# Routing with an earlier logarithm and ranks taken on softplus, with the instruction order made anew

### What does this kernel compute?

```python
logits = jnp.einsum('btd,ed->bte', X, routing_W) + expert_bias
activation = jnp.sqrt(jax.nn.softplus(logits))
top_vals, top_idx = jax.lax.top_k(activation, K)      # K = 2 of E = 8
combine = jnp.sum(jax.nn.one_hot(top_idx, E) * top_vals[..., None], axis=-2)
...
hdn = jax.nn.silu(jnp.einsum('nd,edh->enh', Xf, rW1) + rb1[:, None, :])
y = jnp.einsum('enh,ehd->end', hdn, rW2) + rb2[:, None, :]
routed = jnp.einsum('ne,end->nd', cf, y).reshape(B, T, d)
return shared + routed
```

### Which lines change?

ScalarE's logarithm of the softplus is moved from behind the five bias additions of the expert layers to a place ahead of them. VectorE compares the softplus itself to rank the experts; before, it compared its square root, which GpSimd computes by a power. The root is awaited only by the last operation, which picks the two best values. The order table is made anew for all four engines. On TensorE the steps of stream a stand further ahead of those of P and b, and the filler steps F are gone. On ScalarE and VectorE some steps of stream b stand behind the first S steps where they stood ahead of them.

```diff
--- before.py
+++ after.py
@@ -67,23 +67,23 @@
 
 TURNS = {
     "PE": (
-        "L P2 L P L10 P L P4 L P L8 P L2 a L2 P L3 a L2 a3 L P L P7 L P2 L a L6 a L a2 L a b P3 b F P2 b P b "
-        "P2 a P a2 P a3 P F2 b F8 a2 b F3 b S b T b T S2 T3 S V b T b T2 b T2 b3 T2 S V T b T V b T2 S T2 V "
-        "T2 S T2 V T2 S T2 V T2 S T2 V T S T2 c T V T2 S T2 c V T2 S T2 V T c T S c T2 V T2 c T S V T2 c S T2 "
-        "c T V T c T2 c T2 S V T c T2 V T2 c V c d G c d G4 c G d G d2 G3 d3 c d c d G3 d c G8 d G2 d2 G3 d4 "
-        "G5 d G3 d2 G5 d G5 d19 "),
+        "L P2 L P L10 P L P4 L P L8 P L2 a L2 P L3 a L2 a3 L P L P7 L P2 L a L7 a P a2 L P a b P2 a P a2 b a3 "
+        "b P b P a P2 a P2 S T3 S T b T V T S T b T b S T2 V b T S T b V T b S T b5 T4 V T2 S b T2 b V T2 S "
+        "T2 V T2 S T2 V T2 S T c T V T2 S T2 c V T2 S T2 V T c T S c T2 V T c T S T V c T S T2 c T V T2 c T S "
+        "c T2 V T2 c T2 V T2 c d V c2 d G7 c d G d2 G3 d4 c d c G d G5 c G3 d G3 d2 G d4 G4 d G2 d2 G5 d G4 "
+        "d19 "),
     "DVE": (
-        "L19 a L a L a L5 a2 L a L a L a L2 a4 L2 a6 L a L a2 L a L a2 L a P a3 L a L3 a L a b a b a L2 a L P "
-        "a6 b2 P b a b a2 b P b4 a P a b a2 b a b3 P b a b P b a4 b7 a b a b a P a b2 a b3 a2 b5 S b S5 b S b "
-        "S b S3 b S b4 S b S b2 S2 b6 S b S3 b2 S4 V2 S12 c5 S4 V2 c2 S3 c S c6 S c S c2 S4 c2 S2 c S4 V c V "
-        "c S3 c S c4 S4 c5 d5 V2 d12 c3 d3 c2 d2 c d4 c3 d c4 d2 c d c d c3 d c5 d41 "),
+        "L19 a L a L a L5 a2 L a L a L a L2 a4 L2 a6 L a L a2 L a L a2 L a P a3 L a L3 a L a L a L a L b P a "
+        "b P a13 b2 a P b2 a b P a4 b4 a4 b a b P b4 a P a b2 P b S b S b2 S b S b4 S3 b S b4 S4 b4 S b S b S "
+        "b S b6 S3 b S b S2 b5 S b S b2 V b V S3 b S b S7 c S c4 S4 V2 c S c S3 c7 S2 c S c S c S2 c2 S2 c S4 "
+        "c V c V S3 c S c S4 c6 d c d3 c d V2 d12 c3 d c d c d c d7 c4 d c d c2 d2 c3 d c7 d41 "),
     "ACT": (
-        "L P2 L P3 L P3 a P L8 P L P a4 P a3 P2 L P5 L7 a L a4 L a3 P b P b2 P b3 P b P a b3 S b2 S T b2 T b "
-        "S3 T2 S T S3 T S2 T2 S T2 S4 T2 S T b T S2 T2 S T2 S2 T2 S2 T2 S T2 S2 T2 S2 T2 S2 T2 S T S2 T2 S T "
-        "S2 T2 S2 T2 S2 T2 S2 T2 S T c T S4 T2 S T2 S T S c4 S T2 S2 T2 S T S2 T S T2 S2 T2 S2 T2 S T S T2 c6 "
-        "d c d4 c2 d13 "),
+        "L P2 L P3 L P3 a P L8 P L P a4 P a3 P2 L P5 L8 a6 L P a3 P b3 P b a P b3 P S2 T S T S T S T S T S T "
+        "S T b T S2 b S b2 T2 S b2 T2 S b2 S b T2 S8 T2 S T2 S T2 b S T2 S2 T2 S T2 S2 T2 S2 T2 S T2 S2 T S T "
+        "S T2 S2 T2 S2 T2 S2 T2 S T c T S3 T2 S2 T2 c4 T S3 T S T2 S T S2 T2 S T S5 T2 S T2 S T4 c6 d c d4 c2 "
+        "d13 "),
     "POOL": (
-        "a L2 a2 b a2 b a b a2 b2 a2 b5 c3 d c d3 ")}
+        "a L2 a2 b a3 b a2 b a2 b7 c3 d c d3 ")}
 
 
 class Shifted:
@@ -536,13 +536,14 @@
                 act.wait_ge(sig("abs_ready"), h + 1)
                 s.activation(fr[2], fr[1], ACT.Exp, scale=-1.0).then_inc(sig("e_ready"), 1)
                 yield
+                act.wait_ge(sig("w_ready"), h + 1)
+                s.activation(fr[4], fr[3], ACT.Ln).then_inc(sig("ln_ready"), 1)
+                yield
                 hidden(4, B[0:H0, HTOK:], 1)
                 yield
                 for n in range(4):
                     hidden(n, A[:, HTOK * (n % 2):HTOK * (n % 2 + 1)], 2 + n // 2)
                     yield
-                act.wait_ge(sig("w_ready"), h + 1)
-                s.activation(fr[4], fr[3], ACT.Ln).then_inc(sig("ln_ready"), 1)
                 act.wait_ge(sig("hid_ready"), 5 * h + 5)
                 s.activation(hid4[h], hid4[h], ACT.Silu).then_inc(sig("silu_ready"), 1)
                 s.activation(hid[h][4][0:H0, :], hid[h][4][0:H0, :], ACT.Silu).then_inc(sig("silu_ready"), 1)
@@ -883,13 +884,13 @@
                 ch.join()
                 v.scalar_tensor_tensor(sp, logit, 0.0, t0, ALU.max, ALU.add).then_inc(sig("softplus_ready"), 1)
                 yield
-                dve.wait_ge(sig("act_ready"), h + 1)
+                dve.wait_ge(sig("softplus_ready"), h + 1)
 
                 pair = [P, HT, E0, E0]
                 f4 = [a.rearrange("p (t e j) -> p t e j", t=HT, e=E0) for a in (fc0, fc1)]
-                a_j, a_e = e3(av).unsqueeze(2).broadcast_to(pair), e3(av).unsqueeze(3).broadcast_to(pair)
-                ch.add(v.tensor_tensor(f4[0], a_j, a_e, ALU.is_gt))
-                ch.add(v.tensor_tensor(f4[1], a_j, a_e, ALU.is_equal))
+                s_j, s_e = e3(sp).unsqueeze(2).broadcast_to(pair), e3(sp).unsqueeze(3).broadcast_to(pair)
+                ch.add(v.tensor_tensor(f4[0], s_j, s_e, ALU.is_gt))
+                ch.add(v.tensor_tensor(f4[1], s_j, s_e, ALU.is_equal))
                 yield
                 ch.join()
                 before = wt("before").unsqueeze(1).broadcast_to([P, HT, E0 * E0])
@@ -903,6 +904,7 @@
                 ch.add(v.tensor_reduce(t1, fc0.rearrange("p (k j) -> p k j", j=E0), AX_X, ALU.add))
                 yield
                 ch.join()
+                dve.wait_ge(sig("act_ready"), h + 1)
                 v.scalar_tensor_tensor(cf, t1, 1.5, av, ALU.is_lt, ALU.mult).then_inc(sig("cf_ready"), 1)
                 yield
                 dve.wait_ge(sig("cfT_ps"), h + 1)
```

### What does the profiler show before the change?

One profiled execution on the slowest core, in us unless ns is written; L12 is line 12 of the kernel. 1 busy time (PEld: TensorE's weight loads), 2 busy tenths in 40 slices (PEclk: granted clock), 3 DMA queues, 4 the chain that ended last, 5 costly groups with the idle time before them and its releaser, 6 DMA issues.

```text
span 256.1 us, 5308 instructions
## 1 busy us (share of the span) xinstructions
PE 233.9 (91%) x2008; PEld 164.9 (64%) x2008; DVE 171.0 (67%) x491; ACT 145.5 (57%) x318; POOL 28.0 (11%) x47
## 2 busy tenths in 40 slices
PE   7899999999997999856999999999999969898996
PEld 5322885566955788424586765667686656888585
DVE  2374816999647986665646948986948858824672
ACT  2304551273666600299898999999997453162030
POOL 3100001010205102404003200010001111201000
PEclk9999999999999959996899999999999999999999
DMA  6999939200000001500007000000006999000001
GB/s 213 420 437 407 436 92 207 45 0 0 4 0 3 0 1 42 124 0 0 0 3 166 1 4 3 0 3 0 4 4 246 407 415 425 28 0 1 3 3 41
DMA packets 2904, 26.79 MB, mean 105 GB/s; under 512 B 448, under 2 KB 704, under 8 KB 1344
## 3 DMA queue, kind: packets, MB, share of 16 engines
q1 hardware_dynamic: 2880, 26.47, 28.7%
HBM read 26.20 MB, written 0.26 MB: 103 GB/s over the span
## 4 chain that ended last, share of the span: by engine, by line
PE 53%; DVE 17%; ACT 14%; issue 10%; DMA 2%; POOL 2%; SPq 0%; POOLq 0%; DVEq 0%; ACTq 0%
PE bank L1271 6%; PE bank L1395 6%; PE bank L1249 5%; ACT ctx_sb L557 4%; PE bank L1214 3%; PE bank L1381 3%; DVE ctx_sb L943 3%; ACT work_sb L568 3%; PE bank L1411 2%; DMA ctx_sb<-ctx 2%; PE bank L1354 2%; PE bank L1210 2%; PE bank L1337 2%; PE bank L1587 2%; PE bank L1578 1%
## 5 line engine op out<-in xcount | busy, mean ns | idle before, releaser
L943 DVE CUSTOM_DVE_ANT_0 ctx_sb<-bank,mask_sb 128x512 f32<-128x512 f32 x64 | 41.3, 686 | 14.3 <-PE bank L1381 12.2
L557 ACT ACTIVATE ctx_sb<-ctx_sb,small_sb 128x512 f32<-128x512 f32 x64 | 46.5, 737 | 3.4 <-DVE small_sb L943 3.4
L1395 PE MATMUL bank<-early_sb,ctx_sb 128*128 128x128 f32 x256 | 38.9, 287 | 3.7 <-ACT ctx_sb L557 2.7
L1395 PEld LDWEIGHTS bank<-early_sb,ctx_sb 128*128 128x128 f32 x256 | 28.8, 145 | 18.4 <-issue 11.2
L568 ACT COPY work_sb<-bank 128x512 f32<-128x512 f32 x64 | 35.3, 595 | 2.9 <-PE bank L1395 2.7
L378 POOL TENSOR_TENSOR rstd_sb<-veps_sb,minus_half_sb 128x2 f32<-128x2 f32 (+1 forms) x13 | 10.2, 783 | 158.7 <-DVE veps_sb L641 124.4
L1381 PE MATMUL bank<-k_sb,work_sb 32*128 32x512 f32 x128 | 19.2, 671 | 3.7 <-DVE small_sb L943 3.7
L476 ACT ACTIVATE k_sb<-bank,early_sb 128x512 f32<-128x512 f32 x12 | 8.2, 684 | 21.8 <-PE bank L1210 21.6
L1214 PEld LDWEIGHTS bank<-late_sb,ctx_sb 128*128 128x128 f32 x128 | 16.3, 200 | 4.7 <-issue 4.5
L1214 PE MATMUL bank<-late_sb,ctx_sb 128*128 128x128 f32 x128 | 17.6, 289 | 1.6 <-ACT k_sb L476 1.0
L704 DVE SCALAR_TENSOR_TENSOR work_sb<-bank,early_sb,work_sb 128x512 f32<-128x512 f32 x16 | 11.9, 747 | 9.4 <-PE bank L1249 8.9
(11 more groups left out here) (255 smaller groups left out, 394.1 us busy)
## 6 DMA issues: line engine op xcount, KB each, us to landing
k_sb<-moe_w SPq DMA_DIRECT2D x1, 4096.0 KB, 13.5
ctx_sb<-moe_w SPq DMA_DIRECT2D x1, 4096.0 KB, 17.3
ctx_sb<-ctx SPq DMA_DIRECT2D x3, 1024.0 KB, 15.2
late_sb<-late SPq DMA_DIRECT2D x1, 2895.0 KB, 21.3
mask_sb<-ctx_tok SPq DMA_DIRECT2D x1, 2048.0 KB, 13.2
v_sb<-ctx_tok SPq DMA_DIRECT2D x1, 2048.0 KB, 28.2
mask_sb<-mask SPq DMA_DIRECT2D x4, 512.0 KB, 9.2
mask_sb<-mask SPq DMA_DIRECT2D x8, 256.0 KB, 4.6
```

The lines of the kernel that those rows point to most:

```text
L557: s.activation(sc[u % NSC], sc[u % NSC], ACT.Exp, bias=smin[:, u:u + 1], scale=-1.0, accum_out=rsum[:, u:u + 1]).then_inc(sig("p1_ready"), 1)
L943: v.tensor_tensor_reduce(sc[u % NSC], bank[SB[u % GROUPS]][:, :], mask[:, KEYS * b:KEYS * (b + 1)], MASK_BIG, 3e38, ALU.add, ALU.min, smin ...
L1395: last = nc.tensor.transpose(bank[TB[u % 2]][:, P * k:P * (k + 1)], sc[u % NSC][:, P * k:P * (k + 1)], wt("ident"))
```

### How fast was the old version?

| | before |
|---|---|
| time, us | 260.14 (259.68 to 260.6) |
| profiled execution, us | 258.14, its span 256.1 |
| granted TensorE clock, mean | 0.973 |
| busy, us: PE / DVE / ACT / POOL | 233.9 / 171.0 / 145.5 / 28.0 |
| chain that ended last, share | PE 53%, DVE 17%, ACT 14%, issue 10% |

### What happened to the run time?

The edit saved 3.9% of the run time.

The changed kernel takes 249.64 us (median of 11 runs, 248.45 to 253.58) against 260.62 us (median of 10 runs, 257.8 to 262.79) for the kernel before: ratio 0.9611, 95% interval 0.9563 to 0.9658, so 9 to 11 us faster. The predicted range, 248.5 to 258.5 us around 253, holds it. The ratio compares the fast executions of each kernel alone, so it is not the quotient of the medians.

The account below looks back on a forecast made before the run. The change was to move the masked attention, bound by ScalarE once running and held until then by half 0's queries: 260.1 - 10 (earlier start) + 4 + 1 (given back) - 2 (table changes) = 253.1 us, range 248.5 to 258.5.

Parts of the forecast that it names:

- The kernel waits for half 0's queries ahead of the attention: Ahead of the masked attention: ScalarE all but stands still until first scores at 105.98, waiting for half 0's queries behind routing.
- Coefficients at 78, about 7 us earlier: Half 0's routing: early logarithm, root beside the ranks and new order bring the coefficients from 85.03 to 78.
- 3 us from the logarithm: Half 0's routing: the logarithm moves into ScalarE's free time ahead of the biases, about 3 us earlier.
- 2.9 from the root: Half 0's routing: the root runs beside the ranks instead of ahead of them, 2.9 us.
- First scores at 96, bounded by TensorE's work from 80 to 106: Start of masked attention: some 18 us of TensorE work bound the gain; first scores at about 96, 10 us earlier.
- About 4 us given back on ScalarE by half 1's recurrence: Masked attention: half 1's recurrence falls into the stretch where ScalarE is full, costing about 4 us.
- 1 for ScalarE's waits on VectorE: Masked attention: VectorE, 19.41 of 25 us busy, takes half 1's recurrence too, costing about 1 us in waits.
- 2 for table changes spared: Masked attention: half 1's exponentials need no table change beside those of attention, so about 2 us come back.
- The low-clock stretch "may move", counted as nothing: The stretch at a granted clock of 0.66 may move; nothing was counted for it.
- The way to the other side: Half 1's queries missing after half 0's 32 units; ScalarE stalls 10 us or more, about 264; slower by over 2%: 0.06.

### Why was the prediction right?

**The main cause.** The kernel is faster because the masked attention starts 11.0 us earlier (first exponential at 97.3 instead of 108.3 us; 11.7 if the later start of the profiled execution after is taken off), and neither half of the change does that alone: the new order tables with the old routing took 263.3 us, slower than the 260.6 of before, the new routing in the old order 258.4, and both together 249.6. The routing edits can make half 0's coefficients early, and only the new order lets the engines use that.

**The kernel waits for half 0's queries ahead of the attention: right.** ScalarE was nearly empty from 88 to 106 us before (1.63 us busy) and is busy for 10.95 us there after, from 97.3 on with the attention. In eight kernels that mix the old and new order and routing, the first exponential moved between 97.3 and 109.3 us, while the stretch from it to the last accumulator read kept to 90 to 94.5 us and the rest to 57 to 60: the time follows that start to within a few us.

**Coefficients at 78, about 7 us earlier: right.** They came at 78.16 instead of 85.03, although half 0's routing began 1.6 us later in the profiled execution after (72.46 against 70.90; 0.9 by the new order, 0.7 by that execution's later start). But the prediction added the gains up (3 us from the logarithm, 2.9 from the root, the rest from the order), and they don't add. With the old order the logarithm was 4 us earlier and the coefficients only 0.8 us, because VectorE's fixed sequence had a step of half 1 ahead that was itself waiting for 3.33 us. With the new order, taking back half 0's early logarithm alone cost 4.9 us in the coefficients, counted from the start of the routing, and 10.8 us in the time; taking back the ranks on softplus alone cost 2.0 us in half 0's coefficients, counted the same way, and 7.6 us in the time.

**First scores at 96, bounded by TensorE's work from 80 to 106: right to 1.4 us, the reason right in its first part.** They came at 94.6. From the coefficients to the sum of half 0's expert layers in the residual it was 12.7 us before (85.0 to 97.7) and 7.7 after (78.2 to 85.8): half 1's matmuls and most projections no longer stand between, and the last layer runs at the full clock (2.05 us, where it took 3.20 before). The 6.9 us of the coefficients and the 5.0 us of the layers, less 0.9 us for a longer way from there to the first exponential (10.6 before, 11.5 after), are the 11.0 us. TensorE bounds this as far as half 0's expert layers (7.30 of 7.30 us busy in 78.7 to 86, and the chain that ended last runs through it). Behind them the chain runs through the norm on VectorE and GpSimd (3.4 us), through TensorE again (2.9 us, mostly projections) and from 92.2 on through VectorE, where a scan of half 1's recurrence (1.36 us from 95.27) stands ahead of the first step on the scores (96.56). There the steps of half 1 do stand in the attention's way.

**About 4 us given back on ScalarE by half 1's recurrence: wrong in place.** It was to fall into the stretch where ScalarE is full. It didn't: its exponentials ran at 89.5 to 92.5 us, still ahead of the first attention exponential, in time that had been idle. The stretch of the exponentials grew by 0.8 us, where the terms made 3: 4 for this recurrence, 1 for ScalarE's waits on VectorE, less 2 for table changes spared. None of the three came as forecast. ScalarE waited for VectorE's scores for 2.5 us in that stretch before and for 2.2 after. No table change was spared: three loads of 1.28 us stood in it before (at 112.4, 113.9 and 116.6 us) and four stand in it after (113.0, 115.8, 121.8 and 125.4), and the recurrence loaded its table ahead of the attention in both kernels. The other 2.5 us were lost behind it: from the last accumulator read to half 0's first feed-forward matmul of the linear attention it was 2.7 us before (198.8 to 201.5) and is 4.7 after (188.6 to 193.3), so the last steps of attention, turns and outputs on a full TensorE (24.89 of 25 us busy in 140 to 165, and the chain that ended last passes through TensorE for 66% of the span, where it was 53), trail the exponentials by more. That TensorE and not ScalarE now binds there is read from the chain; no run took work off either of them. The last 0.5 us lie behind that matmul, in a stretch that was granted a clock of 0.96 after and 1.00 before. So 11.0 - 0.8 - 2.5 = 7.7 us lie between the profiled executions, against 7.0 predicted, and that the 3 us given back were nearly met is luck: they came in another place and for another reason. The medians are 11.0 us apart, since the profiled execution of the kernel before, granted 0.973 where the median of 19 others was 0.960, took 2.5 us less than its median, and that of the changed kernel 0.8 us more.

**The low-clock stretch "may move", counted as nothing: it moved, and the term was mis-sized.** Before, it lay on half 0's expert layers (0.66 in 88 to 98), which the attention waits for: the last took 3.20 us and two smaller ones 1.22 each, where after they take 2.05 and 0.71. That is 2.2 of the 5.0 us by which the way through these layers is shorter. A second stretch lay on the attention's units (0.66 in 115 to 125). After, the first lies on units of the attention (0.57 in 98 to 106) and the second on half 1's expert layers (0.66 in 125 to 135): the last takes 3.77 us there and took 2.05 before, so that they end at 133.2 us as before although half 1's coefficients come 3.2 us earlier (119.4 against 122.6). What that costs in time was not isolated.

The clock is also a part of why the new order is so bad with a late operand. It is not why the old order gains so little from the new routing: there the coefficients themselves came only 0.8 us earlier. With the new order and the old routing TensorE waited 6.37 us for the coefficients, and was then granted 0.50 of its clock, the lower of two levels, for 13 us, just when it ran half 0's expert layers: 3.78 us where the changed kernel needs 1.99 and 2.05. With half 0's logarithm late the wait was 4.33 us and the same layers took 3.78 us each. With the ranks on the root it was 1.42 us, the first of the layers ran at full clock and the last took 3.78. With 26 filler matmuls in the 6.37 us wait, and nothing computed differently, the first of these layers was back at 1.99 us and the first exponential came 4.0 us earlier, counted from the start of the routing, with the coefficients unchanged. Of the 12.6 us that the old routing costs the new order at the first exponential, 6.9 are thus the later coefficients, 4.0 came back with the fillers, and 1.6 is what the last layer, slow still, takes more. By the Trainium skill, "TensorE: Matmul & The Clock Gate", in the part on what is actually happening, the throttled state is the default and activity releases it; the fall behind the two long waits agrees, at 0.50 of the clock.

**What stays open.** A wait isn't the whole rule. With the ranks on the root and 11 filler matmuls in the 1.42 us wait, TensorE was busy from 75 to 85 us without a gap, and the last expert layer still took 3.68 us; the same layer took 3.68 us behind the 26 fillers. In the changed kernel it took 2.05 us. What spares it there was not isolated. Nor was it isolated why the 11 fillers helped half 1 (granted clock 0.86 instead of 0.57 in 130 to 142 us) more than half 0, where they brought 1.2 us at the first exponential; the time fell by 2.8 us, from 257.3 to 254.5. On the time itself the 26 fillers stay inconclusive (ratio to before 1.0054, 0.9996 to 1.0113, against 1.0131, 1.0066 to 1.0197 without).

**The way to the other side**, half 1's queries late while half 0's 32 units run out, did not come in the changed kernel: half 1's expert layers ended at 133.2 us, where they ended before too, and from 140 to 165 ScalarE was busy for 24.97 of 25 us.

### What carries over to other kernels?

Where each engine runs a fixed order, a faster step is worth nothing until the order lets its reader come forward, and an order made for a fast step can be worse than the old one when the step is slow, as it was here (263.3 against 260.6 us): time such edits together, and read the pair as one change. Ahead of an empty stretch of the engine that bounds the next stage, follow the chain back to the first small operation and count from there; the stage's own length hardly moved here (90 to 94.5 us in eight kernels). When TensorE is made to wait for a late operand, look at the granted clock of what follows and price that as well: in these runs a wait of 4.3 to 6.4 us was followed by expert layers at nearly twice their length. And before two traces are subtracted, look for a point that the edits don't touch: here the executions were up to 1.7 us apart at the first matmul on the context, which hid more than half of the 2.0 us that one edit cost.

### What did the runs show of the hardware?

- A float32 matmul instruction of this kernel leaves two matmul records: 26 fillers gave 52 records in 5.97 us (0.23 us a filler), 52 gave 104 in 11.78 us.
- GpSimd's power takes 0.70 to 1.02 us on 128x2 elements in the changed kernel and, over the kernels, 2.90 to 3.02 us on 128x16; beside the ranks (1.5 us on VectorE) it is now the last to end in the routing.
- A load of ScalarE's table took 1.28 us each time. The Trainium skill, "ScalarE: Activation LUTs", in its section on what a table load costs, gives 1283 ns for the load, which the trace agrees with, and a drain of 1380 ns beside it, which it doesn't: the exponential ended at 72.68, the load began at 72.70 and the logarithm at 73.99.
- The low clock also came with no gap ahead of it: 3.68 us for 16 matmuls that take 2.05 at full clock, after 10 us of a TensorE that was always busy (the changed kernel with the ranks on the root and 11 fillers, 75 to 85 us). In the changed kernel TensorE was as busy over the same 10 us, and the layer took 2.05 us.
